# Six edits to an eight-core kernel: order of ACT's work in the projection, start-up loads, three correction rows on DVE, and deeper buffers in the output product and at the end

### What does this kernel compute?

```python
def reference(x, ...):                       # per core: one batch row, x is 2048 x 1024
    xn = _layernorm(x)
    s = attn(xn)                             # below; output s, 2048 x 1024
    g = _silu(ffn(xn))                       # two layers of _layer
    return x + s * g

def attn(x):                                 # channel attention
    normed = layernorm(x) * ln_g + ln_b
    v, gate = split(silu(normed @ W_hidden + b_hidden))
    qk = silu(normed @ W_qk + b_qk)
    q = qk * os_gamma[0] + os_beta[0]
    k = qk * os_gamma[1] + os_beta[1]
    sim = einsum('bid,biD->bdD', q, k) / seq_len      # 2048 x 2048
    out = v * sum(softmax(sim), axis=-1)[:, None, :] * gate
    return out @ W_out + b_out + x

def _layer(x):                               # twice, with weights of its own
    q, k, v = split(shift_token(x) @ wqkv)   # shift: second half of the columns from the row before
    q, k = rotary_xpos(l2norm(q) * qs, l2norm(k) * ksc)
    x = x + local_attention(q, k, v) @ wo    # window 512, the block and the one before it
    a, g = split(layernorm(shift_token(x)) @ w1 + b1)
    return x + (a * gelu(g)) @ w2 + b2
```

### What does the change do?

- Projection, ACT: HT of tile t + 1 is copied in round t, ahead of that round's roots, and no longer in round t + 1 behind AT.
- Start: wqkv is loaded in 24 pieces of 128 KB, by thirds of its columns in the order in which PE uses them, four at a time with two batches under way, after the first two tiles of x have landed; W_qk comes behind it and behind the table's product. Before, each of wqkv's 8 pieces and then W_qk's 8 was issued at once.
- Sim: blocks 0, 8 and 15 (before: 0 alone) get both rank-one terms from DVE, and POOL computes the other 13. SP's last load of A waits for DVE's block 15 as well.
- W_out: XR is a ring of 3, loaded by SP behind VGT. POOL waits only for its slot.
- Layer 1's groups of the hidden size are 7, 7 and 8 (before: 8, 7, 7).
- End: seven pairs of buffers instead of three; the first three pairs are loaded once the norm of layer 1 is done, the next four after the last product with W1.

```diff
@@ -19,9 +19,11 @@
 WIN = 512
 HID, HIDP = 2730, 2816
 KH = HIDP // 128
-GROUPS = ((0, 8), (8, 15), (15, 22))
+GROUPS = (((0, 8), (8, 15), (15, 22)), ((0, 7), (7, 14), (14, 22)))
 EPS = 1e-5
 SUM_STEPS = (7, 8, 10, 11, 12)
+Z_DVE = (0, 8, 15)
+Z_POOL = tuple(d for d in range(16) if d not in Z_DVE)
 NEG = -1e30
 
 
@@ -307,11 +309,12 @@
         self.WOUT = [at("WOUTa", [128, 11, 512], BF16, 191), at("WOUTb", [128, 5, 512], BF16, 106)]
         self.VGT = at("VGT", [128, 2, 16, 128], BF16, 0)
         self.XBS = at("XBS", [128, 2, 512], F32, 184)
-        self.XR = at("XR", [128, 512], F32, 188)
+        self.XR = at("XR", [128, 3, 512], F32, 88)
         self.SO = at("SO", [128, 2, 512], F32, 180)
 
-        self.FS = at("FS", [128, 3, D], F32, 128)
-        self.FX = at("FX", [128, 3, D], F32, 140)
+        pos = (160, 168, 176, 128, 136, 144, 152)
+        self.FS = [at(f"FS{i}", [128, D], F32, p) for i, p in enumerate(pos)]
+        self.FX = [at(f"FX{i}", [128, D], F32, p + 4) for i, p in enumerate(pos)]
         self.PS = nc.alloc_psum_tensor("PS", [128, 8, 512], F32)
 
     def bank(self, b):
@@ -435,19 +438,30 @@
 
     def pool_proj(self, pool):
         h, sem = self.h, self.sem
-        for k in range(DT):
-            pool.dma_start(out=self.WQKV[0][:, k, :], in_=h["wqkv"][0][k * 128:(k + 1) * 128, :]
-                           ).then_inc(sem["wqkv_in"], 16)
+        for t in range(2):
+            pool.wait_ge(sem[f"x_in{t}"], 16)
+        for n, (p, k) in enumerate((p, k) for p in (2, 0, 1) for k in range(DT)):
+            batch = n // 4
+            part = sem["wqkv_a" if batch % 2 == 0 else "wqkv_b"]
+            if n % 4 == 0 and batch >= 2:
+                pool.wait_ge(part, 64 * (batch // 2))
+            pool.dma_start(out=self.WQKV[0][:, k, p * 512:(p + 1) * 512],
+                           in_=h["wqkv"][0][k * 128:(k + 1) * 128, p * 512:(p + 1) * 512]
+                           ).then_inc(part, 16)
         pool.dma_start(out=self.BQR[:], in_=h["bqk_row"][:]).then_inc(sem["bq_in"], 16)
-        for k in range(DT):
-            pool.dma_start(out=self.WQK[0][:, k, :],
-                           in_=h["W_qk"][k * 128:(k + 1) * 128, 0:1024]
-                           ).then_inc(sem["wqk_in"], 16)
         pool.wait_ge(sem["rot_in"], 32)
         pool.tensor_tensor(self.TAB[:].rearrange("p t f d -> p t (f d)"),
                            self.TAB[:].rearrange("p t f d -> p t (f d)"),
                            self.SQ[0][:, 0:256].unsqueeze(1).to_broadcast([128, NT, 256]),
                            op=ALU.mult).then_inc(sem["tab_done"], 1)
+        for k in range(DT):
+            if k == 0:
+                pool.wait_ge(sem["wqkv_a"], 192)
+            if k == 4:
+                pool.wait_ge(sem["wqk_in"], 64)
+            pool.dma_start(out=self.WQK[0][:, k, :],
+                           in_=h["W_qk"][k * 128:(k + 1) * 128, 0:1024]
+                           ).then_inc(sem["wqk_in"], 16)
         for t in range(NT):
             if t >= 3:
                 self.pool_qsum(pool, t - 3, 0)
@@ -505,8 +519,6 @@
             if t >= lag:
                 self.pe_qk_half(pe, 0, t - lag)
             if t < NT:
-                if t == 0:
-                    pe.wait_ge(sem["wqkv_in"], 16 * DT)
                 self.pe_qkv(pe, 0, t)
             if 1 <= t <= NT:
                 self.pe_qk_t(pe, 0, t - 1)
@@ -531,6 +543,9 @@
         for p in (2, 0, 1):
             if T >= 1 and p == 0:
                 pe.wait_ge(sem["qn_done"], T)
+            if T == 0:
+                pe.wait_ge(sem["wqkv_a"], 64 * (1 + (2, 0, 1).index(p)))
+                pe.wait_ge(sem["wqkv_b"], 64 * (1 + (2, 0, 1).index(p)))
             for k in range(DT):
                 mm = pe.matmul(self.bank(2 + p), self.HT[l][:, T % 3, k, :],
                                self.WQKV[l][:, k, p * 512:(p + 1) * 512],
@@ -594,13 +609,14 @@
                                         self.bank_bf(0)[:, k * 128:(k + 1) * 128], AF.Identity,
                                         bias=self.lnb[:, k:k + 1], scale=self.lng[:, k:k + 1])
                 ev.then_inc(sem["at_ev"], 1)
-                self.act_shift_ev(act, 0, t)
             if t >= lag:
                 self.act_silu(act, 0, t - lag)
             if 0 <= t < NT:
                 self.act_qkv_ev(act, 0, t)
             if 0 <= t + 2 < NT:
                 self.act_cast(act, 0, t + 2)
+            if 0 <= t + 1 < NT:
+                self.act_shift_ev(act, 0, t + 1)
             if t < NT:
                 self.act_window(act, t)
 
@@ -1165,17 +1181,17 @@
         sem = self.sem
         b = d % 2
         dve.wait_ge(sem["g_ev"], 4 * (d + 1))
-        if d == 0:
-            dve.scalar_tensor_tensor(self.TR[:, 0, :], self.C[:], self.bet0[:, 0:1],
-                                     self.TR[:, 0, :], op0=ALU.mult, op1=ALU.add
+        if d in Z_DVE:
+            dve.scalar_tensor_tensor(self.TR[:, b, :], self.C[:], self.bet0[:, d:d + 1],
+                                     self.TR[:, b, :], op0=ALU.mult, op1=ALU.add
                                      ).then_inc(sem["dve_chain"], 1)
             self.dc += 1
             dve.wait_ge(sem["dve_chain"], self.dc)
-            dve.scalar_tensor_tensor(self.TR[:, 0, :], self.B1V[:], self.gs[:, 0:1],
-                                     self.TR[:, 0, :], op0=ALU.mult, op1=ALU.add
+            dve.scalar_tensor_tensor(self.TR[:, b, :], self.B1V[:], self.gs[:, d:d + 1],
+                                     self.TR[:, b, :], op0=ALU.mult, op1=ALU.add
                                      ).then_inc(sem["t_add"], 1)
         else:
-            dve.wait_ge(sem["z_done"], 4 * d)
+            dve.wait_ge(sem["z_done"], 4 * (Z_POOL.index(d) + 1))
             dve.tensor_tensor(self.TR[:, b, :], self.TR[:, b, :], self.Z[:], op=ALU.add
                               ).then_inc(sem["t_add"], 1)
         dve.wait_ge(sem["t_add"], d + 1)
@@ -1206,15 +1222,15 @@
         pool.wait_ge(sem["c_done"], 6)
         pool.wait_ge(sem["const2_in"], 16 * 10)
         pool.wait_ge(sem["qkt_tp"], 16)
-        for d in range(1, 16):
-            if d >= 2:
-                pool.wait_ge(sem["t_add"], d)
+        for n, d in enumerate(Z_POOL):
+            if n >= 1:
+                pool.wait_ge(sem["t_add"], Z_POOL[n - 1] + 1)
             for c in range(4):
                 cs = slice(c * 512, (c + 1) * 512)
                 pool.tensor_scalar(self.Z[:, cs], self.C[:, cs], self.bet0[:, d:d + 1], None,
                                    op0=ALU.mult).then_inc(ch, 1)
-                if d > 1 or c:
-                    pool.wait_ge(sem["z_done"], 4 * (d - 1) + c)
+                if n or c:
+                    pool.wait_ge(sem["z_done"], 4 * n + c)
                 pool.tensor_scalar(self.Y[:], self.B1V[:, cs], self.gs[:, d:d + 1], None,
                                    op0=ALU.mult).then_inc(ch, 1)
                 self.pc += 2
@@ -1243,7 +1259,8 @@
         sp.wait_ge(sem["o_mm"], 16)
         load_a(1)
         load_a(2)
-        sp.wait_ge(sem["z_done"], 60)
+        sp.wait_ge(sem["z_done"], 4 * len(Z_POOL))
+        sp.wait_ge(sem["t_add"], 16)
         load_a(3)
         sp.wait_ge(sem["g_mm"], 64)
         sp.wait_ge(sem["qsum"], 32)
@@ -1439,7 +1456,7 @@
     def dve_hidden(self, dve):
         sem = self.sem
         ch = sem["dve_chain"]
-        dve.wait_ge(sem["z_done"], 60)
+        dve.wait_ge(sem["z_done"], 4 * len(Z_POOL))
         dve.memset(self.RSH[0][0][0:1, :], 0.0).then_inc(sem["rsh_zero"], 1)
         for t in range(NT + 6):
             if t < NT:
@@ -1471,7 +1488,7 @@
         sem = self.sem
         if l or gi:
             pool.wait_ge(sem["x_mm"], 96 * l + 32 * gi)
-        m0, m1 = GROUPS[gi]
+        m0, m1 = GROUPS[l][gi]
         for m in range(m0, m1):
             i = m - m0
             pool.dma_start(out=self.W2[i // 4][:, i % 4, :],
@@ -1489,7 +1506,7 @@
                 pool.wait_ge(sem[f"rsh{s}"], self.rsh_val[15 - (15 - s) % 3])
         pool.wait_ge(sem["lt_tp"], 16 * (l + 1))
         pool.wait_ge(sem["wo_mm"], 32 * (l + 1))
-        for gi, (m0, m1) in enumerate(GROUPS):
+        for gi, (m0, m1) in enumerate(GROUPS[l]):
             self.pool_w2(pool, l, gi)
             for m in range(m0, m1):
                 if m + 3 < KH:
@@ -1523,8 +1540,8 @@
 
     def pe_w2_group(self, pe, l, gi):
         sem = self.sem
-        m0, m1 = GROUPS[gi]
-        ld = sum(b - a for a, b in GROUPS[:gi + 1])
+        m0, m1 = GROUPS[l][gi]
+        ld = sum(b - a for a, b in GROUPS[l][:gi + 1])
         pe.wait_ge(sem["w2_in"], 16 * (KH * l + ld))
         for t in range(NT):
             if t % 4 == 0:
@@ -1571,7 +1588,7 @@
     def dve_prod(self, dve, l, i):
         sem, I = self.sem, 88 * l + i
         m, c = self.units[i]
-        m0 = max(g[0] for g in GROUPS if g[0] <= m)
+        m0 = max(g[0] for g in GROUPS[l] if g[0] <= m)
         dve.wait_ge(sem["a_mm"], I + 1)
         dve.wait_ge(sem["gelu"], I + 1)
```

(53 more changed lines are left out.)

### Where does the old version spend its time?

One profiled execution on the slowest core, in us unless ns is written; L12 is line 12 of the kernel. 1 busy time (PEld: TensorE's weight loads), 2 busy tenths in 40 slices (PEclk: granted clock), 3 DMA queues, 4 the chain that ended last, 5 costly groups with the idle time before them and its releaser, 6 DMA issues.

```text
span 2654.5 us, 36425 instructions; the slowest of 8 cores (2620.8 to 2654.5 us)
## 1 busy us (share of the span) xinstructions
PE 2265.4 (85%) x11832; PEld 1035.2 (39%) x11832; DVE 1204.9 (45%) x2036; ACT 985.1 (37%) x1840; POOL 803.8 (30%) x640
## 2 busy tenths in 40 slices
PE   1778788899995879999999997787998459999996
PEld 0333334344442334434444443333444224444442
DVE  3776303777763660012323235834666642323337
ACT  2555435456542574311010104434566352011122
POOL 2011231677774266411002004045632231000000
PEclk9888799899997889999999998998899579999999
DMA  7211321000014634254432202066333205132229
GB/s 152 68 48 44 66 68 33 1 1 1 1 33 99 161 79 84 56 84 57 77 40 38 32 2 59 17 161 138 96 91 86 63 2 78 17 52 32 44 73 324
DMA packets 188233, 176.54 MB, mean 67 GB/s; under 512 B 77746, under 2 KB 147730, under 8 KB 187794
## 3 DMA queue, kind: packets, MB, share of 16 engines
q0 software_dynamic: 84624, 78.79, 18.8%
q1 hardware_dynamic: 103426, 95.41, 12.1%
HBM read 193.05 MB, written 29.36 MB: 84 GB/s over the span
## 4 chain that ended last, share of the span: by engine, by line
PE 63%; DVE 10%; ACT 8%; DMA 7%; issue 6%; POOL 4%; SPq 1%; DVEq 0%; ACTq 0%; POOLq 0%
PE PS L1519 23%; PE PS L1538 10%; PE PS L1362 7%; PE PS L535 5%; PE PS L944 3%; PE PS L576 3%; DMA XR<-x 3%; PE PS L895 2%; PE PS L931 2%; PE PS L1640 2%; POOL XBS L1737 2%; ACT AT L593 2%; PE PS L976 1%; DMA FX<-x 1%; PE PS L1325 1%
## 5 line engine op out<-in xcount | busy, mean ns | idle before, releaser
L1519 PE MATMUL PS<-NTF,W1s 128*128 128x512 bf16 x2816 | 624.9, 385 | 23.5 <-ACT GE L1562 15.5
L1577 DVE SCALAR_TENSOR_TENSOR PROD<-PS,b1a,GE 128x512 bf16<-128x512 f32 x176 | 131.9, 751 | 644.9 <-PE PS L1519 473.3
L1519 PEld LDWEIGHTS PS<-NTF,W1s 128*128 128x128 bf16 x2816 | 278.6, 99 | 365.7 <-issue 44.5
L1562 ACT ACTIVATE GE<-PS,b1g 128x512 bf16<-128x512 f32 x176 | 120.9, 689 | 684.7 <-PE PS L1519 684.7
L1029 ACT ACTIVATE PTG<-PS 128x640 bf16<-128x640 bf16 (+4 forms) x256 | 164.4, 642 | 251.4 <-PE PS L931 251.3
L1362 PE MATMUL PS<-A,WH 128*128 128x512 bf16 x1024 | 232.6, 388 | 29.0 <-DMA WH<-whag 24.7
L944 PE MATMUL PS<-QK 128*128 128x512 bf16 x1024 | 244.9, 385 | 0.9 <-ACT QK L634 0.9
L1085 DVE TENSOR_REDUCE NM<-PS 128x1 f32<-128x640 f32 (+4 forms) x256 | 178.5, 734 | 136.8 <-PE PS L900 135.8
L1538 PE MATMUL PS<-W2a,PROD 128*128 128x512 bf16 x768 | 198.1, 381 | 16.4 <-DVE R L1604 16.4
L1038 ACT ACTIVATE PB<-PS,NM 128x640 bf16<-128x640 f32 (+4 forms) x256 | 184.2, 730 | 46.7 <-DVE NM L1085 46.5
L1604 DVE TENSOR_TENSOR R<-R,PS 128x512 f32<-128x512 f32 x192 | 130.8, 687 | 148.0 <-PE PS L1538 148.0
(11 more groups left out here) (164 smaller groups left out, 3088.5 us busy)
## 6 DMA issues: line engine op xcount, KB each, us to landing
W1s<-w1ag POOLq DMA_DIRECT2D x44, 512.0 KB, 5.9
VGT<-vg_scr SPq DMA_DIRECT2D x32, 512.0 KB, 5.0
XT<-x SPq DMA_DIRECT2D x16, 512.0 KB, 4.1
WH<-whag POOLq DMA_DIRECT2D x16, 512.0 KB, 7.8
R<-x SPq DMA_DIRECT2D x16, 512.0 KB, 4.3
vg_scr<-VG POOLq DMA_DIRECT2D x16, 512.0 KB, 3.2
XR<-x POOLq DMA_DIRECT2D x32, 256.0 KB, 3.4
s_scr<-SO SPq DMA_DIRECT2D x32, 256.0 KB, 2.9
```

What stands on the lines that cost most here:

```text
L1519: mm = pe.matmul(self.bank(b), self.W1[m % 3][:, k, side * 128:(side + 1) * 128], self.NTF[:, k, c * 512:(c + 1) * 512], start=(k == 0), s ...
L1577: dve.scalar_tensor_tensor(self.PROD[:, m - m0, c * 512:(c + 1) * 512], self.bank(2 * self.pair[l][i] + 1), self.b1a[:, KH * l + m:KH * l ...
```

### How long did it take before?

| | before |
|---|---|
| median of 3 runs | 2653.27 us (2648.29 to 2682.8) |
| profiled execution, time | 2656.05 us |
| its span, slowest core | 2654.5 us (cores 2620.8 to 2654.5) |
| PE busy | 2265.4 us, 85% |
| DVE busy | 1204.9 us, 45% |
| ACT busy | 985.1 us, 37% |
| POOL busy | 803.8 us, 30% |

### What was predicted before the run?

No single engine was taken to bound the kernel, as PE waits in six independent places. The terms summed to 83 us less, cut to 75 for losses between stages: 2578 us, range 2550 to 2608.

### Faster or slower?

New time over old: 0.9606, so faster.

| | before | after |
|---|---|---|
| executions compared | 2639.94 to 2653.27 us | 2541.2 and 2544.72 us |
| ratio of after to before | | 0.9606, 95% interval 0.9546 to 0.9666 |
| span of the profiled execution's slowest core | 2654.5 us | 2539.6 us |
| span, median of the 8 cores of that execution | 2637.4 us | 2532.9 us |

The median of all four executions of after, 2593.02 us, contains two in which a die ran at a lower granted clock; the ratio leaves them out, and with them one of before that stood apart at 2682.8 us. It puts the kernel at 0.9606 x 2653.27 = 2549 us: 104 us faster, where 75 was forecast.

The account below looks back on a forecast made before the run.

Parts of the forecast that it names:

- Projection: Projection: PE's 3.5 us wait for HT goes, but only 1.4 us a tile is gained, 21 us over 15 tiles.
- Start: Start of the kernel: the first HT's 19.07 us wait for a shift transfer falls to about 8 us, 11 us gained.
- Sim: Sim: PE's 24.7 us wait for WH goes, but DVE and row shifts, 11 us earlier, pace what follows: 12 us.
- six independent stretches: PE waits in six places, no single engine bounds, each edit touches one place, so gains add: 83 us less.
- the 8 us: Whole kernel: some of the 83 us gain is lost between stages, leaving a forecast of 75 us.
- Attention of layer 1: W_out rounds: XR's ring cuts 7.3 us to 5.3, or about 6 if VGT limits; 1.5 us over some 19 rounds, 27 us.
- Groups, loads and end: Layer 1: 32 products moved into the last group gain 7 us; loads beside W1, W2 may cost 4; end gains 9.
- The rival: ACT's HT wait delays roots, projection gains nothing, VGT holds W_out rounds at 7 us: about 2625 us; within 2%: 0.17.

### Why was the prediction wrong?

The kernel came out 104 us faster (ratio 0.9606, interval 0.9546 to 0.9666), at about 2549 us, just outside the forecast of 2578 with 2550 to 2608. The forecast was a sum of six independent stretches, 83 us, less 8. The form of the sum held; two of its terms, both ahead of sim, were too small, and the 8 us should not have been taken off.

**The main cause of the gain** is that PE waits less in four stretches, and half of it lies ahead of sim: by the end of the projection 50 us of the 104 are won (median of the cores, 308.6 to 258.7 us at its last product). Attention of layer 1 gives 26.5 us, sim with the hidden product 15 (640.9 to 626.0), the end 11. Put into the kernel before one at a time, the start-up loads made the projection end 20 us earlier and ACT's order 35 us; the ring for XR made attention 27.5 us shorter; blocks 8 and 15 on DVE made sim with the hidden product 11.4 us shorter.

**Projection, mis-sized (the step that failed).** The prediction took 1.4 us a tile, 21 us, out of a wait of 3.5 us for HT (the shifted rows, transposed), because DVE's QR and the roots would follow close behind. It named two pieces of the new loop, but it never added the loop up, and no number stands behind the 1.4. Before, the loop ran through HT, 8.05 us of products, SQ (the squares of q and k), the roots of their sums, and AT (the normed rows, transposed): 17.0 us a tile. Timeline of before, core 7, from the end of the products that started at 198.99 us to the next HT (the one before started at 197.67):

```profile
207.19 1.03 ACT L647 ACTIVATE SQ<-PS 128x1024 f32<-128x1024 f32 x1 [3.93 <-PE PS L535]
...
209.90 1.28 ACT L709 ACT_TABLE_LOAD   x1 [0.74 <-DVE VB L743]
...
211.98 2.92 ACT L593 ACTIVATE AT<-PS,lnb,lng 128x128 bf16<-128x128 bf16 x8 [0.26 <-ACT RB L712]
...
214.75 1.06 ACT L627 ACTIVATE HT<-PS 128x1024 bf16<-128x1024 bf16 x1
```

With ACT's order changed alone the loop is QN to QR on DVE (q and k normalised, then rotated; 10.0 us), PE's transposes of QR and of the shifted rows behind it (1.9), HT (1.0), the roots with their table load (2.0), 14.9 us in one turn and 14.7 a tile on average: 2.2 us a tile, 33 us in all, where 21 were forecast. The products themselves went from 8.05 to 5.35 us for 24, and PE no longer idles 3.5 us ahead of them. (The prediction gave 5 us for them at the full clock; the product rows it pointed to have 48 in 12.64 us, 6.3 for 24.) In the kernel before, the weight loads under these products first start 0.43 us apart; 24 of them in 5.35 us are 0.22 us apart, so the granted clock goes from the lower of its two levels (1.2 GHz) to the higher (2.4 GHz), and over the projection the mean granted clock of the slowest core rose from 0.81 to 0.92. The Trainium skill, page "TensorE: Matmul & The Clock Gate", section "Wait — 56ns, not 53.3ns?", gives 426.7 ns and 215.7 ns between starts of products with 512 columns at the two levels; this case's trace agrees, with 0.43 and 0.22 us. But the products are off the new loop, and the clock counts there only through the transposes: the gap from QR to HT was 2.9 us in a turn in which they ran slowly and 1.9 us in the next.

**Start, mis-sized.** The prediction took 11 us, for the shift transfer (a tile's rows moved down by one) falling from 19.07 us to 8. That transfer did give about 11, but two delays ahead of it were put at nothing. Timeline of before, core 7, and the time to landing of ACT's first constant there:

```profile
21.66 1.28 ACT L709 ACT_TABLE_LOAD   x1 [21.66 <-DMA lnb<-lnb_t]
...
24.56 1.06 ACT L620 ACTIVATE XNB<-XT 128x1024 bf16<-128x1024 f32 x1 [1.07 <-DVE XT L675]
...
50.87 0.59 PE L523 MATMUL PS<-ident,XNB 128*128 128x128 bf16 x4 [20.27 <-DMA XNH<-XNB]
```
```profile
lnb<-lnb_t SPq DMA_DIRECT2D x1, 4.0 KB, 17.6
```

ACT's first operation stood until 21.7 us for a constant of 4 KB, which landed 17.6 us after its issue, beside 5 MB of weights; after the change it took 6.8 us, and ACT starts at 10.8 (10.9 us won). Then XNB, the shift's source, was ready at 25.6 us, but SP was still issuing other loads and took 4.7 us to issue the transfer, which got under way at 31.7; after the change this takes 1 us and not 6 (5 won). Last, PE had the shifted rows 19.2 us later, and 7.8 after (11 won). These are times of core 7 before and core 5 after; as the median of the cores the first product starts at 25.9 us instead of 53.4. With the start-up loads changed alone, 20 of these 27.5 us last to the end of the projection, as the later thirds of the weights come only at 41 us. A run in which POOL waited for x and then issued all loads at once, without batches, kept 16 of the 20: there the constant took 7 us, and the transfer still 20.7.

Together the two edits give 50 us, 5 less than the 55 of the two alone, against the 32 that were forecast. These 18 us, and the 8 taken off without a number behind it, are nearly all of the 29 us between 75 and 104.

**Sim, right in size.** Forecast 12 us: PE's wait for WH goes, but DVE's end of block 15, 11 us earlier, paces what follows. The wait went. With blocks 8 and 15 moved alone the last sum came 11.7 us earlier behind the first unit of the hidden product (8.6 us earlier after C), and the stretch from C to the last unit was 11.4 us shorter; in the whole change it was 14.9 us. As the stretch gained more than the last sum did, that DVE alone paces it is not shown. Moving block 8 did harm: with block 15 alone the stretch was 4.6 us shorter still, 3.1 of them before the first unit, where the cores differ by under 4 us; the other 1.5 are within the spread of the cores. POOL, idle for 5 us a block, was not what set the pace of the blocks, and DVE takes two passes of 2.35 us where it took one of 2.28.

**Attention of layer 1, right in size, in part by luck.** Forecast 27 us: 1.5 us over some 19 rounds of POOL (which is 28.5), the round falling from 7.3 us to 5.3, or to 6 with VGT's transfer as the next limit. With the ring alone the mean round fell from 7.4 to 5.4 us (core 0), the lower of the two, and over 29 rounds, not 19. POOL was then through 44.5 us sooner from its first round to its last (288.3 to 243.8), but the stage was only 27.5 us shorter, and 26.5 in the whole change. What holds the stage then is mostly PE's own products; VGT's transfers, of 4.0 to 6.4 us, are 10% of the chain there (core 5 after).

**Groups, loads and end, right.** Forecast 7 us less for the 32 products that move into the last group, 4 us more for the loads beside layer 1, and 9 us less at the end: 12 us. The stretch from the last product with V to the last product with W1 is 3.0 us shorter (506.9 to 503.9 us as the median of the cores; PE waits 2.3 us for a W1 load there, 0.3 before), and the end 11.2 us, 80.7 to 69.5, although the 32 products now lie in it. These two edits were not run alone, so how the gain at the end divides between loading three pairs early and having seven pairs of buffers is open.

**The rival, not seen.** That ACT's wait for HT would push the roots back until nothing is gained did not happen: the roots come right behind HT, after a table load of 1.3 us, and the loop still shrank. Nor did VGT hold POOL's rounds at 7 us; they fell to 5.4.

### What carries over to other kernels?

When small transfers run beside a bulk load, follow the whole chain from the first constant to the first product, and count each transfer and each issue in it, not only the one that shows as the longest wait (here 11 us of 27). When an edit takes an engine's work off a loop, write the new loop out and add its pieces from the rows; the wait that disappears is not the gain (here 3.5 us of wait, a period 2.2 us shorter). And read a stage on all cores before explaining it: the slowest core of before and the slowest of after differed by 34 us from the start of the hidden product to its end, where the medians of the cores differ by 18.

### What did the runs show of the hardware?

- A 4 KB load from SP landed 17.6 us after its issue with 5 MB of weights from POOL under way, and 6.8 us after it where POOL issued its first weights only at 8.4 us; 1.5 MB of x went ahead of it in both. SP's issues of small loads, 0.4 to 1.3 us each until 9 us, then took 1.9 to 4.9 us each, and 4.7 us for the first piece of the shift transfer; after the change the same small loads took 0.4 to 0.9 us to issue. POOL's and SP's loads are in different queues: with XR's 8.4 MB moved from POOL to SP, POOL's went from 78.79 to 70.40 MB and SP's from 95.41 to 103.80. What they have in common are the core's 16 DMA engines, which were busy for 0.96 of the first 26 us before and still for 0.91 after (core 0).

```profile
16.59 2.79 SPq L400 DMA_DIRECT2D b1g<-b1g_t  x1
19.42 4.86 SPq L400 DMA_DIRECT2D gam<-gam_t  x1
...
26.90 6.65 SPq L422 DMA_DIRECT2D XNH<-XNB  x2
```

- The same DVE operation, T1a, took 0.41 us by itself and 2.19 us while POOL added a tile into QSUM; in the kernel after, core 5, this stretched it in 10 of 16 tiles. The Trainium skill, page "GPSIMD Engine Reference", section "1. Specifications", says that POOL's SBUF interfaces are shared with DVE and contend with DVE instructions that read two inputs from SBUF; T1a is one, and the trace agrees. By these two durations keeping the two apart might be worth up to 1.8 us in such a tile, an estimate that was not tried.
- One and the same stretch, from the first to the last unit of the hidden product, took 301.5 to 318.7 us on the eight cores of the profiled execution of before, 284.8 to 293.1 us after. With ACT's order alone changed, the same instructions from there to the first product with W_out took 605 to 611 us on the four cores with a mean granted clock of 0.97 and 618 to 621 us on the four with 0.94.
